# Setup of a two-layer graph network: a wrapped one-hot per tile for the degrees, and the setup's steps in another order

**Trace summary.** One profiled execution on the slowest core, in us unless ns is written; L12 is line 12 of the kernel. 1 busy time (PEld: TensorE's weight loads), 2 busy tenths in 40 slices (PEclk: granted clock), 3 DMA queues, 4 the chain that ended last, 5 costly groups with the idle time before them and its releaser, 6 DMA issues.

```text
span 778.4 us, 17166 instructions
## 1 busy us (share of the span) xinstructions
PE 624.4 (80%) x5018; PEld 499.9 (64%) x5018; DVE 590.6 (76%) x1906; ACT 275.5 (35%) x645; POOL 508.3 (65%) x568
## 2 busy tenths in 40 slices
PE   3434999979899508999999888999999888999871
PEld 2221989969799305777667666677666666677661
DVE  4998779799795888877767777777777777777456
ACT  2045777747673593222212121221211121221205
POOL 2033777767678516777777777777777777777740
PEclk9999999989999858999999999999999999999955
DMA  5014232222221022223222222222222222232212
GB/s 146 0 61 118 79 79 77 76 64 76 62 73 41 0 86 72 66 70 78 64 68 64 67 66 65 67 72 74 65 67 67 65 67 64 67 73 57 69 25 82
DMA packets 37241, 52.53 MB, mean 67 GB/s; under 512 B 11067, under 2 KB 25026, under 8 KB 37218
## 3 DMA queue, kind: packets, MB, share of 16 engines
q0 software_dynamic: 17792, 36.47, 18.3%
q1 hardware_dynamic: 16636, 13.60, 6.0%
q10 hardware_dynamic: 2790, 2.20, 1.1%
HBM read 46.62 MB, written 5.60 MB: 67 GB/s over the span
## 4 chain that ended last, share of the span: by engine, by line
POOL 30%; issue 21%; DVE 19%; PE 16%; DMA 7%; ACT 3%; DVEq 2%; SPq 1%; POOLq 1%; ACTq 0%
POOL keys_room L526 30%; PE z_ps L762 7%; DMA keys_room<-x_dram,idx 6%; DVE keys_room L1061 3%; PE ring_ps L753 3%; PE misc L859 2%; DVE sum L1082 2%; PE ring_ps L886 2%; DVE oh_src L1060 2%; DVE Y L1082 1%; DVE stats L1204 1%; DVE keys_room L1021 1%; PE z_ps L900 1%; DVEq L1082 1%; DVE sum L1154 1%
## 5 line engine op out<-in xcount | busy, mean ns | idle before, releaser
L526 POOL DMA_INDIRECT keys_room<-x_dram,idx x364 | 345.4, 949 | 136.5 <-issue 127.9
L859 PE MATMUL misc<-Xparts,sum 128*128 128x384 bf16 x1300 | 230.9, 329 | 3.1 <-DVE keys_room L1231 3.1
L1222 DVE TENSOR_TENSOR sum<-misc,node_id 128x3200 bf16<-128x3200 f32 x54 | 188.1, 3485 | 15.3 <-PE misc L847 15.3
L859 PEld LDWEIGHTS misc<-Xparts,sum 128*128 128x128 bf16 x1300 | 128.6, 100 | 77.5 <-DVE keys_room L1231 4.2
L683 ACT COPY late<-ring_ps 128x384 f32<-128x384 f32 x104 | 49.8, 479 | 328.8 <-PE ring_ps L886 328.8
L886 PE MATMUL ring_ps<-room,keys_room 128*128 128x96 f32 x832 | 128.6, 283 | 41.6 <-DMA keys_room<-x_dram,idx 41.3
L762 PE MATMUL z_ps<-room,Xparts 128*128 128x216 bf16 x1200 | 153.2, 259 | 10.8 <-DVE Y L1082 10.8
L886 PEld LDWEIGHTS ring_ps<-room,keys_room 128*128 128x128 f32 x832 | 114.7, 194 | 59.8 <-DMA keys_room<-x_dram,idx 53.0
L443 POOL DMA_INDIRECT late<-xs_dram,idx x128 | 122.6, 958 | 43.3 <-issue 38.3
L607 ACT CAST room<-ring_ps 128x300 bf16<-128x300 f32 x288 | 114.4, 412 | 45.3 <-PE ring_ps L753 35.5
L762 PEld LDWEIGHTS z_ps<-room,Xparts 128*128 128x128 bf16 x1200 | 113.4, 99 | 21.9 <-DVE Y L1082 12.0
(11 more groups left out here) (179 smaller groups left out, 487.4 us busy)
## 6 DMA issues: line engine op xcount, KB each, us to landing
types<-in_edge_type_dram SPq DMA_DIRECT2D x111, 64.0 KB
keys_room<-x_dram,idx POOLq DMA_INDIRECT x364, 2.5
late<-xs_dram,idx POOLq DMA_INDIRECT x128
x_dram<-Xs SPq DMA_DIRECT2D x6, 256.0 KB
out_dram<-Y SPq DMA_DIRECT2D x24, 64.0 KB
xs_dram<-Xparts SPq DMA_DIRECT2D x1, 1248.0 KB
xs_dram<-Xparts SPq DMA_DIRECT2D x1, 1056.0 KB
W<-in_L_gnn_weight_dram ACTq DMA_DIRECT2D x1, 512.0 KB, 5.5
```

The costliest lines, as they stand in the source:

```text
L526: g.indirect_dma_start(G[:, q, :], None, x1_dram[:, :], bass.IndirectOffsetOnAxis(ap=idx[:, b, j:j + 1], axis=0)).then_inc(s_g[q], 16)
L859: last = t.matmul(misc[0][:, 0:3 * D], oh_pick[:, n, h, :], Xparts[:, h, :, :].rearrange("p c f -> p (c f)"), start=(h == 0), stop=(h == H ...
L1222: v.tensor_tensor(oh_pick[:, n, :, :], misc[1][:, n * P:(n + 1) * P].unsqueeze(1).to_broadcast([P, HB, P]), node_id[:, :].unsqueeze(2).to_ ...
```

**Starting point.**

| what | value |
|---|---|
| median of three runs | 779.77 us |
| profiled execution, its own time | 780.56 us |
| its span in the trace | 778.4 us |
| TensorE busy | 624.4 us (80%) |
| VectorE busy | 590.6 us (76%) |
| GpSimd busy | 508.3 us (65%) |
| ScalarE busy | 275.5 us (35%) |
| mean granted TensorE clock | 0.95 |

**Reference program.**

```python
# layer 0
deg = segment_sum(ones, dst)
dinv = where(deg > 0, rsqrt(deg), 0)
agg = segment_sum((x @ W)[src] * (dinv[src] * dinv[dst])[:, None], dst) + b
y = relu(agg)
x = layernorm(x + gamma * (y - mean(y, 0)) * rsqrt(var(y, 0) + 1e-5) + beta)
# layer 1
coef = w_comp[etype]                                   # 32 types, 8 bases
msg = sum_b((x[src] @ weight[b]) * coef[:, b][:, None]) * norm
x = layernorm(x + relu(segment_sum(msg, dst) + bias))
```

**Patch.** Every tile group gets one one-hot of 256 columns, made against a row of indices that runs twice from 0 to 127; the one-hot of its node j is a slice of it that starts j columns further left. The largest span over the groups is taken as one column per partition, transposed by one product and reduced over 128 elements. Copies of the bases into rows move from VectorE to ScalarE. The tables of sources and the keys are made before the wait for the degrees. The difference of x and its first part goes to another buffer than Y, Y's clearing moves from GpSimd to VectorE's first instruction. The first edge types and the small loads of sources are issued ahead of the stores, ScalarE's first one-hots of types stand ahead of the root of the degrees, and the transposes' copies stand between its casts.

```diff
-        iota_row = sb("iota_row", [P, P], FP16)
+        iota_wrap = sb("iota_wrap", [P, 2 * P], FP16)
+        iota_row = iota_wrap[:, 0:P]
...
-        hist_lo = oh_key[...]                    # 48 one-hots of 128
+        wrap, at = inside(keys_room, 0, BF16, TG, 2 * P)
...
+        hist_blk, at = inside(late, NPAD, BF16, ITEMS, HB)
+        diff = late[:, 0:NPAD].rearrange("p (h f) -> p h f", h=HB)
...
# SyncE: behind the loads of the edges, ahead of the stores of the scaled rows
+            sp.wait_ge(s_pad, 3)
+            load_types(sp, 0)
+            for n, tile in enumerate(PICKS):
...
# GpSimd
-            pool.wait_ge(s_xs, 6)
-            g.memset(sum0b, 0.0).then_inc(s_zero, 1)
# ScalarE
+            act.wait_ge(s_tr, 3)
+            a.copy(base_row0[:, :], misc[0][0:1, :])
+            a.copy(base_row[:, :], misc[0][0:1, :]).then_inc(s_edges, 1)
...
             type_one_hots(0)
 
+            n_pass = passes(act)
+            act.wait_ge(s_histmm, n_pass * ITEMS + ITEMS)
+            a.activation(dinv[:, :], misc[1][:, 0:HB], ACT.Sqrt, bias=ones[:, 0:1]).then_inc(s_deg, 1)
...
             for part in range(2):
                 for half, hs in enumerate(halves):
                     act.wait_ge(s_xs, part * 2 + half + 1)
-                    a.copy(Xp[part][:, hs, :], (Xs, Y)[part][:, hs, :]).then_inc(s_act, 1)
+                    a.copy(Xp[part][:, hs, :], (Xs, diff)[part][:, hs, :]).then_inc(s_act, 1)
+                    if part == 1:
+                        x_transposed(range(half, half + 1))
+            x_transposed(range(2, QH))
# TensorE
-            for k, col in ((0, base_t), (1, max_t)):
-                for g in range(TG):
-                    last = t.matmul(misc[k][0:1, g * P:(g + 1) * P], col[:, g:g + 1], ident[:, :], ...)
+            pe.wait_ge(s_span, 1)
+            t.matmul(misc[1][0:1, 0:P], span_col[:, :], ident[:, :], start=True, stop=True).then_inc(s_tr, 1)
+            pe.wait_ge(s_rel, 1)
+            by_edge(0, rel_t)
+            for g in range(TG):
+                last = t.matmul(misc[0][0:1, g * P:(g + 1) * P], base_t[:, g:g + 1], ident[:, :], ...)
...
                 for q in range(ITEMS):
-                    pe.wait_ge(s_hist, w * ITEMS + (q + 1))
-                    t.matmul(misc[1][:, 0:HB], hist_lo[:, q, :], hist_blk[:, q, :],
+                    g, j = q // WIN, q % WIN
+                    if j == 0:
+                        pe.wait_ge(s_hist, w * TG + (g + 1))
+                    t.matmul(misc[1][:, 0:HB], wrap[:, g, P - j:2 * P - j], hist_blk[:, q, :],
# VectorE
+            v.memset(sum0b, 0.0).then_inc(s_zero, 1)
...
+            done(v.tensor_tensor(span_t[:, :], max_t[:, :], base_t[:, :], ALU.subtract))
+            v.tensor_reduce(span_col[:, :], span_t[:, :], AX_X, ALU.max).then_inc(s_span, 1)
...
-            v.tensor_copy(base_i[:, :], misc[0][0:1, :])
-            v.tensor_copy(base_row0[:, :], misc[0][0:1, :])
-            done(v.tensor_copy(base_row[:, :], misc[0][0:1, :]))
-            done(v.tensor_tensor(span_row[:, :], misc[1][0:1, :], base_row[:, :], ALU.subtract))
-            done(v.tensor_reduce(span_max[:, :], span_row[:, :], AX_X, ALU.max))
+            done(v.tensor_reduce(span_max[:, :], misc[1][0:1, 0:P], AX_X, ALU.max))
...
+                for g in range(TG):
+                    v.tensor_scalar(wrap[:, g, :], iota_wrap[:, :], base_lo[:, g:g + 1], None, ALU.is_equal)
...
-                for q in range(ITEMS):
-                    v.tensor_scalar(hist_lo[:, q, :], iota_row[:, :], node_lo[:, q:q + 1], None,
-                                    ALU.is_equal).then_inc(s_hist, 1)
+                for g in range(TG):
+                    part = slice(g * WIN, (g + 1) * WIN)
+                    v.tensor_tensor(hist_blk[:, part, :], hist_blk[:, part, :],
+                                    node_cnt[:, part].unsqueeze(2).to_broadcast([P, WIN, HB]),
+                                    ALU.mult).then_inc(s_hist, 1)
...
             pair_starts().then_inc(s_two, 1)
+            ...                                  # keylo and src_hi from src_i, moved up
+            make_keys()
             dve.wait_ge(s_deg, 1)
...
-            make_keys()                          # stood between the two subtractions
```

More of the change, by code:

```diff
@@ L115, in gnn_kernel @@
         max_t = sb("max_t", [P, TG], F32)
+        span_t = sb("span_t", [P, TG], F32)
+        span_col = sb("span_col", [P, 1], F32)
+        base_int = sb("base_int", [P, TG], I32)
+        base_lo = sb("base_lo", [P, TG], F32)
         rel = sb("rel", [P, TILES], F32)
@@ L168, in gnn_kernel @@
         ITEMS = TG * WIN
-        hist_lo = oh_key[:, :, :].rearrange("p s k -> p (s k)")[:, 0:ITEMS * P].rearrange("p (q n) -> p q n", n=P)
+        wrap, at = inside(keys_room, 0, BF16, TG, 2 * P)
         Y_all = sb("Y", [P, HB * D], F32)
@@ L174, in gnn_kernel @@
         oh_pick, at = inside(sum0, 0, BF16, 2, HB, P)
-        hist_blk, at = inside(Y_all, 0, BF16, ITEMS, HB)
+        hist_blk, at = inside(late, NPAD, BF16, ITEMS, HB)
+        diff = late[:, 0:NPAD].rearrange("p (h f) -> p h f", h=HB)
         rel_half = sb("rel_half", [P, TG * P], FP16)
@@ L199, in gnn_kernel @@
         node_bits, at = inside(tables, at, I32, ITEMS)
-        node_lo, at = inside(tables, at, F32, ITEMS)
         node_hi, at = inside(tables, at, F32, ITEMS)
@@ L267, in gnn_kernel @@
         s_ohw = sem("s_ohw")
+        s_rel = sem("s_rel")
+        s_span = sem("s_span")
         s_relw = sem("s_relw")
@@ L347, in _ @@
             load_edges(ew_t, eweight.rearrange("e o -> (e o)"), s_lew)
+            sp.wait_ge(s_pad, 3)
+            load_types(sp, 0)
+            stride = RING * P
+            for n, tile in enumerate(PICKS):
+                e0 = tile * P
+                last = e0 + (RINGS - 1) * stride
+                sp.dma_start(picks_i[0:RINGS - 1, n, :], src[e0:last].rearrange("(r x) -> r x", x=stride)[:, 0:P]
+                             ).then_inc(s_lpick, 16)
+                sp.dma_start(picks_i[RINGS - 1:RINGS, n, :], src[last:last + P].rearrange("(r x) -> r x", r=1)
+                             ).then_inc(s_lpick, 16)
+                sp.dma_start(picks_i[RINGS:RINGS + 1, n, :], src[e0:e0 + P].rearrange("(r x) -> r x", r=1)
+                             ).then_inc(s_lpick, 16)
             words = Xparts[:, :, :, :].rearrange("p h i f -> p h (i f)").bitcast(F32)
@@ L358, in _ @@
             sp.dma_start(xs_dram[(HB - 1) * P:N, :], words[0:NTAIL, HB - 1, :]).then_inc(s_xsst, 16)
[L360 to L371, removed]
             sp.wait_ge(s_apart, 1)
@@ L411, in _ @@
             imprecise = dict(allow_small_or_imprecise_dtypes=True)
-            g.iota(iota_row[:, :], [[1, P]], base=0, channel_multiplier=0, **imprecise)
+            g.iota(iota_wrap[:, :], [[0, 2], [1, P]], base=0, channel_multiplier=0, **imprecise)
             g.iota(iota_keys[:, :], [[1, KEYS]], base=1, channel_multiplier=0, **imprecise)
@@ L555, in _ @@
             act.dma_start(X[0:NTAIL, HB - 1, :], x[(HB - 1) * P:N, :]).then_inc(s_lx, 16)
-            act.wait_ge(s_tr, 3)
+            act.wait_ge(s_tr, 2)
             a.copy(relw[:, :], ring_ps[0][:, 0:TILES])
             a.copy(rel[:, :], ring_ps[0][:, 0:TILES]).then_inc(s_edges, 1)
+            act.wait_ge(s_tr, 3)
+            a.copy(base_row0[:, :], misc[0][0:1, :])
+            a.copy(base_row[:, :], misc[0][0:1, :]).then_inc(s_edges, 1)
+            act.wait_ge(s_tr, 4)
             a.copy(src_i[:, TILES:TILES + RING], ring_ps[1][:, 0:RING]).then_inc(s_edges, 1)
             a.copy(src_i[:, 0:TILES], ring_ps[1][:, 0:TILES]).then_inc(s_edges, 1)
-            act.wait_ge(s_tr, 4)
+            act.wait_ge(s_tr, 5)
             a.copy(ew[:, :], ring_ps[2][:, 0:TILES]).then_inc(s_ew, 1)
[L566 to L572, removed]
-                    a.copy(Xp[part][:, hs, :], (Xs, Y)[part][:, hs, :]).then_inc(s_act, 1)
[L575 to L578, removed]
             def type_one_hots(n):
@@ L591, in _, with x_transposed @@
             type_one_hots(0)
+            n_pass = passes(act)
+            act.wait_ge(s_histmm, n_pass * ITEMS + ITEMS)
+            a.activation(dinv[:, :], misc[1][:, 0:HB], ACT.Sqrt, bias=ones[:, 0:1]).then_inc(s_deg, 1)
+            def x_transposed(qs):
+                for q in qs:
+                    hs, cols = four(q)
+                    act.wait_ge(s_xT, q + 1)
+                    a.copy(sum0[:, cols], xT_ps[q % 2][:, 0:cols.stop - cols.start]).then_inc(s_xTc, 1)
+            for part in range(2):
+                for half, hs in enumerate(halves):
+                    act.wait_ge(s_xs, part * 2 + half + 1)
+                    a.copy(Xp[part][:, hs, :], (Xs, diff)[part][:, hs, :]).then_inc(s_act, 1)
+                    if part == 1:
+                        x_transposed(range(half, half + 1))
+            x_transposed(range(2, QH))
             act.sem_inc(s_cnt, 4)
@@ L706, in _, with by_edge @@
             pe.wait_ge(s_const, 1)
```

(55 more changed lines are left out.)

**Effect.** The edit saved 2.4% of the run time.

The changed kernel takes 761.62 us (median of four, 761.26 to 761.99) where the kernel before takes 780.18: a ratio of 0.9762, 95% interval 0.9748 to 0.9777, or 18.6 us less. The profiled execution took 761.75 us, its span is 759.6 us, 18.8 less than before. TensorE's mean granted clock in it is 0.949 (0.950 before).

What follows compares the result with a forecast made beforehand. The setup chain up to TensorE's first count of sources was taken as the bound: its start moves from 67.8 to 47.5 us, 20.3 less, with 1 us given back, for 760.5 us; range 753 to 767 us.

Steps and rivals of the forecast that it cites:

- the counting would start near 12.4 us: Setup: with the pass count taken from one column, the counting, which began at 18.77 us, should begin near 12.4.
- a hold-up by the clearing on VectorE: Setup: the 3,200-element clearing, now VectorE's first work, might hold up GpSimd's clearings, so that counting begins near 14 us.
- four wide one-hots in place of 48: Setup on VectorE: 7.89 us of 48 one-hots become four of 256 wide, about 1.1 us; the weights' product costs 1.5.
- TensorE's 48 products: Setup's new tail, at 0.1 us each; VectorE's tables, keys and pair one-hots, some 6 us, lie beside it.
- the forecast 34: Setup: the start of the scaling moves from 39.48 us to about 34.
- the split of x gains because it no longer waits for keys: Setup: splitting x no longer waits for keys and ends near 45 instead of 55.4 us.
- TensorE's first count of sources starts near 47.5: End of the setup: the transposes end last, near 47.5 us, so the count starts there instead of 67.8: 20.3 us less.
- this gain reaches the end nearly whole: Steady loop: it has the same work in both kernels, so the first count's gain should reach the end nearly whole.
- 1 us given back by the gathers: Start of the loop: the gather, once 2.2 us behind the first count, starts 5 behind and uses up its slack.
- the 7.5 assumed: Between split and gather: the stores of the scaled rows land about 7.5 us after the split's end near 45.
- the way to no gain: Loop: stalls move, TensorE's clock falls to half for longer; 40 us more ends near 780.5 us; within 0.2%: 0.02.

**Why the prediction was right, and which step of it missed.**

The main cause of the 18.6 us: VectorE's setup got shorter, and so the scaled rows reach DRAM earlier, and the gathers, whose start sets the end of layer 0's loop, start 16.2 us earlier (53.85 instead of 70.0 us in the traces); the loop ends 17.3 us earlier. Of the 16.2 us, 13.2 are the earlier end of the split. Some 3.3 are the edge types: before, GpSimd's last step ahead of the first gather stood 4.3 us in front of it, as the gather waited for what ScalarE does behind the types, and now 1.0. The stores themselves land some 0.4 us later behind the split. With the edge types and the small loads put back behind the stores, the rest of the change was worth 13.5 us (766.56 against 780.09 us); the types alone were worth 5.9 us (774.18).

Within VectorE's setup, the part of the one-hots is shown by a run: with the 48 one-hots back the kernel took 769.79 us, 8.2 more than the changed one's 761.62, and the scaling came 7.05 us later. The shorter way to the pass count is read from the trace only: the counting starts 6.8 us earlier, and no run has this part alone or leaves it out.

The forecast was 760.5 us, and the direction, the size and the range held. Point by point:

- That the counting would start near 12.4 us, or 14 with a hold-up by the clearing on VectorE: right, 11.98. The clearing ran from 1.46 to 4.19 us beside GpSimd's clearings, which took 0.20 us each as before; the hold-up did not come.
- That four wide one-hots in place of 48 take 1.1 us and the product with the weights in four parts 1.5: right, 0.87 and 1.61.
- That TensorE's 48 products, at 0.1 us each, are the new tail, with VectorE's tables and keys beside them: wrong. They took 1.65 us together, 0.034 each, and the root of the degrees was done at 25.63 us; VectorE's moved tables and keys, from 25.25 to 31.1 us, are what the scaling waits for. By the prediction's own figures, too, 48 products at 0.1 us (4.8) end before some 6 us of tables. The scaling started at 31.48, earlier than the forecast 34.
- That the split of x gains because it no longer waits for keys: the keys no longer stand in it, but moving them saved nothing that the trace shows. The scaling gained only 8.0 of the some 13.8 us that the pass count and the one-hots gave, and the split behind it gained the 5.2 that make 13.2. No run moves the tables and keys alone.
- That the split ends near 45 and TensorE's first count of sources starts near 47.5: near, 42.2 and 45.5, so the gain at this point was 22.3 us and not 20.3.
- That this gain reaches the end nearly whole, with 1 us given back by the gathers: this is the term that was mis-sized. 5.0 of the 22.3 us were lost by the end of the loop. The gathers started 8.3 us behind the first count, not 5, because the last of the stores landed near 52.6 us, 10 behind the split instead of the 7.5 assumed. TensorE then waited 3.75 us for gathered tiles in its first batch and ran the 3.6 us behind that at a granted clock of 0.53. Runs show that the gather's start and not the first count sets the loop's end: with the gathers held back by 3.7 us and the first count left as it was, the kernel took 765.94 us; with two thirds of the stored bytes moved ahead, 758.72. Over all eight kernels traced, the loop took 173.7 to 175.9 us from its first gather, and 176.7 to 185.5 from the first count.
- The 10 us could be read before the change: GpSimd's copy that waits for the stores' landing stood 10.3 us behind the split (55.38 us) there too, hidden behind the wait for the types.

```profile
65.69 0.25 POOL L435 COPY stage<-tables 128x36 f32 x1 [7.45 <-DVE keys_room L1061]
```

- The forecast put the landing at 52.5 us, and it came near 52.6 only because the split ended 2.8 us before its forecast. At the loop's end the earlier first count and the larger loss are errors of opposite sign, 2.0 and 4.0 us. The span's 18.8 us are these 17.3, 0.3 up to the last gather of layer 1, and 1.2 in the tail behind that (31.0 against 32.2 us); the tail was between 30.4 and 32.1 in the other six runs, and why stays open. That the total came within 1.1 us of the forecast is in part luck.

Behind the stores' landing stands one more thing that the prediction did not see: the last store holds 53 rows, and traffic went on near 20 GB/s, a sixteenth of the 320 before, for its last 2 us. Issued as 48 rows and 5, that tail vanished, and the first gather started at 52.13 instead of 53.85 us; the kernel's 760.07 us are not clear of the changed kernel's 761.62. The Trainium skill, "DMA: Bandwidth & Descriptors", section "Why a DMA increments its semaphore by 16 and not by 1", says that a transfer from SyncE's or ScalarE's queue is spread over the largest number of engines, at most 16, that divides the slowest dimension of both its sides. By that rule 53 rows go to one engine and 48 to sixteen; the two traces agree, with 20 to 23 GB/s in the first.

The clock was named as the way to no gain, with some 40 us more at half rate. It came in part. Up to the loop's end the granted clock stood at 0.50, the level of 1.2 GHz, for some 17 us in four stretches, against some 10 us in two before. The whole microseconds of these, after and then before:

```profile
core 0: us, PE busy (x) PEld busy (x) DVE busy (x) ACT busy (x) POOL busy (x), PEclk, DMA share, GB/s
48.00:51.00 3.00, 3.00 (x10) 0.53 (x9) 3.00 (x18) 3.00 (x11) 0.00 (x0) 0.50 0.68 179
65.00:68.00 3.00, 3.00 (x22) 2.44 (x21) 0.00 (x0) 1.54 (x4) 2.13 (x3) 0.50 0.25 71
144.00:150.00 6.00, 4.55 (x24) 3.61 (x25) 6.00 (x42) 1.63 (x4) 2.48 (x4) 0.50 0.12 33
192.00:194.00 2.00, 2.00 (x12) 1.55 (x11) 2.00 (x16) 0.82 (x2) 1.19 (x2) 0.50 0.00 0
```

```profile
161.00:167.00 6.00, 4.36 (x23) 3.46 (x24) 6.00 (x41) 1.49 (x4) 1.72 (x4) 0.50 0.09 24
209.00:212.00 3.00, 3.00 (x18) 2.33 (x17) 3.00 (x22) 1.25 (x4) 1.57 (x3) 0.50 0.00 0
```

The first of the four lies in the counts, behind 2 us in which TensorE was busy for 1.18, and cost nothing that shows: from the first count to the first batch's products it took 6.2 us, against 7.5 before at 1.00. The second is the one behind the gathers' waits. The other two lie, like both of before, behind 2 us and more in which TensorE did nothing (141 to 144 and 188 to 190 us; before, 158 to 162 and 205 to 207). With two thirds of the stored bytes moved ahead, the waits were 1.6 us and the clock was 1.00 from 55 to 75 us; with the last store issued as 48 and 5 rows, the waits were 2.0 us and it still fell there, to 0.54.

**What to carry to other kernels.**

Where two producers feed a loop, ask of each what sets its start, and test by a run which start moves the end; it need not be that of the engine that is busiest. Here it was GpSimd's gathers, issued one every 1.25 us: in 170 us from the first one on, their queue waited only 5.6 us for keys. A wait that an early start uncovers (a store's landing) was hidden behind the old one, and its length is read from the issue to the first consumer in the trace of before: 10.3 us there, 10.7 after, from the second store's issue to GpSimd's copy. Work moved beside another engine's work is free only if that other work is longer; here the root of the degrees was ready 5.5 us before the moved tables ended.

**What the runs showed of the hardware that was not expected.**

- A store of 53 rows of 768 bytes ran at 20 to 23 GB/s at the end of 2.4 MB at 320 GB/s, and cost the gather's start 1.7 us; split into 48 and 5 rows it did not.
- A product of 128x128 weights with 25 columns took 0.034 us in a row of 48 (1.65 us), with a load of weights for each, at a granted clock of 1.00.
- A clearing of 128x3200 f32 took 2.73 us on VectorE and left GpSimd's clearings at 0.20 us; the same clearing on GpSimd, 2.81 us, held a VectorE one-hot that otherwise takes 0.28 us for 2.87.
- With the granted clock at 0.50 over the whole of 30 to 50 us (in the run with the last store spread) the first count started at 45.95 us, against 45.53 with it at 1.00 up to 46 us: TensorE's clock hardly shows in this setup. The four timed executions of the changed kernel have mean granted clocks from 0.927 to 0.949 and times from 761.26 to 761.99 us.
